# Order of work where a linear-attention kernel passes from its attention phase to its FFN phase

### Which function is being tuned?

```python
x = x + attn(layernorm(x), Wq, Wk, Wv, Wo, Wa, ba)
x = x + ffn(layernorm(x), CB, SCB, bias)

def attn(x, ...):            # 16 heads of 64
    q, k = elu(x @ Wq) + 1, elu(x @ Wk) + 1
    v, a = x @ Wv, sigmoid(x @ Wa + ba + 2.0)
    # for every position t:
    S = a[t] * S + outer(k[t], v[t]);  z = a[t] * z + k[t]
    out[t] = (q[t] @ S) / (q[t] @ z + 1e-6)
    return out @ Wo
def ffn(x, CB, SCB, bias):
    return (x @ CB.T) * (SCB / 127.0) + bias
```

### Which lines change?

SyncE issues the FFN weights' loads right behind those of chunk 2's rows, ahead of two groups of stores. GpSimd makes chunk 0's inverse deviation before it scales the weights. VectorE makes chunk 0's residual and deviation, then the scale, and then normalises the last attention output. ScalarE issues the loads of chunk 3's rows before it splits the FFN weights, and the wait for all attention stores stands at chunk NC - 2's loads. VectorE splits chunk 0's turned columns ahead of chunk 1's transposition and chunk 3's rows.

```diff
--- before.py
+++ after.py
@@ -539,6 +539,7 @@
                     for h in range(2):
                         sp.wait_ge(oT_lo_ready[h], 1)
                     load_attn(sp, 2, 0)
+                    ffn_weights()
                 if exists(i - 2):
                     store_rows(1, i - 2, one[-2])
                 if b == 1 and exists(i):
@@ -562,8 +563,6 @@
                     load(1, 1)
                 if exists(i - 1):
                     store_rows(0, i - 1, one[-1])
-                if isinstance(i, int) and i == NC:
-                    ffn_weights()
                 if isinstance(i, int) and i == NC - 4:
                     output_weights(0)
                 if isinstance(i, int) and i == NC - 2:
@@ -657,11 +656,11 @@
                         made = pool.tensor_tensor(x4[:, kt, :, :], x4[:, kt, :, :], norm_b[:, 1, :, :], ALU.mult)
                     made.then_inc(xT_normal, 1)
                 if isinstance(i, int) and i == NC:
+                    inverse_deviation2(1)
                     pool.wait_ge(wf_loaded, 16 * KT)
                     pool.wait_ge(scaled, 1)
                     for kt in range(KT):
                         pool.tensor_tensor(raw_wf[kt], raw_wf[kt], scale, ALU.mult).then_inc(wf_scaled, 1)
-                    inverse_deviation2(1)
 
             def step2(i, _, b):
                 if exists(i):
@@ -861,8 +860,6 @@
 
                 if exists(i + 1):
                     rows_hi(r64[1], one[-1], 1 - b)
-                if isinstance(i, int) and i == 1:
-                    ffn_weights_hi()
                 if isinstance(i, int) and i == 2:
                     turned_hi(1, 0)
                 elif exists(i - 2):
@@ -875,12 +872,14 @@
                     if not isinstance(i, int):
                         ahead = act.snap(ahead)
                         act.compute_val(ahead)
-                    if isinstance(i, int) and i == 1:
+                    if isinstance(i, int) and i == NC - 4:
                         for r in range(2):
                             act.wait_ge(attn_stored[r], 64 * NC)
                     for r in range(2):
                         act.wait_ge(oT_lo_ready[r], one[0])
                     load_attn(act, ahead, b)
+                if isinstance(i, int) and i == 1:
+                    ffn_weights_hi()
                 if isinstance(i, int) and i == NC:
                     act.wait_ge(F_ready, NC - 2)
                     turned_hi(2, 1 - b)
@@ -1199,11 +1198,11 @@
                     if exists(i - r) and exists(i + 1 - r):
                         carried_on(r)
                 if isinstance(i, int) and i == NC + 1:
-                    normalised(1)
+                    residual(1, 16, 0)
+                    residual_deviation(1)
                     dve.wait_ge(scale_loaded, 16)
                     nc.vector.tensor_scalar(scale, scale, 1.0 / 127.0, None, ALU.mult).then_inc(scaled, 1)
-                    residual(1, 16, 0)
-                    residual_deviation(1)
+                    normalised(1)
 
             steps(dve, step, -1, NC + 2)
 
@@ -1220,6 +1219,8 @@
 
                 if exists(i - 1):
                     residual_normal(one[-1], 1 - b)
+                if isinstance(i, int) and i == 2:
+                    turned_lo(1, 0)
                 if exists(i - 2) and exists(i):
                     dve.wait_ge(x1n_ready, one[-1])
                     if exists(i - 4):
@@ -1228,9 +1229,7 @@
                                         x1n[1 - b].rearrange("p (b f x) -> p x b f", f=SQ, x=4)).then_inc(x1t_ready, 1)
                 if exists(i + 1):
                     rows_lo(one[1], 1 - b)
-                if isinstance(i, int) and i == 2:
-                    turned_lo(1, 0)
-                elif exists(i - 2) and exists(i - 1):
+                if exists(i - 3) and exists(i - 1):
                     dve.wait_ge(fT_hi_ready, one[-2])
                     nc.vector.tensor_tensor(fT_lo[b], fT_in[b], fT_hi[b].bitcast(fp32), ALU.subtract)\
                         .then_inc(fT_lo_ready, 1)
```

### What did one profiled run look like?

One profiled execution on the slowest core, in us unless ns is written; L12 is line 12 of the kernel. 1 busy time (PEld: TensorE's weight loads), 2 busy tenths in 40 slices (PEclk: granted clock), 3 DMA queues, 4 the chain that ended last, 5 costly groups with the idle time before them and its releaser, 6 DMA issues.

```text
span 1981.0 us, 69665 instructions
## 1 busy us (share of the span) xinstructions
PE 1943.0 (98%) x26926; PEld 1693.1 (85%) x26926; DVE 1652.1 (83%) x2918; ACT 691.2 (35%) x1288; POOL 389.6 (20%) x368
## 2 busy tenths in 40 slices
PE   7999999999999999999999999999979999999998
PEld 6888888888889888888888898888758888888886
DVE  7788888888888888888888888888867777777776
ACT  5333343334333433343334333433412222222221
POOL 3222222232222223322222232222010000000000
PEclk9999999999999999999999999999989999999999
DMA  7333343444344444443344444335457777777775
GB/s 214 88 92 97 98 116 95 109 106 109 94 99 99 110 100 107 106 104 96 97 107 102 109 105 107 96 96 133 107 143 192 193 195 194 191 193 193 194 192 142
DMA packets 604995, 253.66 MB, mean 128 GB/s; under 512 B 433056, under 2 KB 547232, under 8 KB 604960
## 3 DMA queue, kind: packets, MB, share of 16 engines
q1 hardware_dynamic: 569824, 221.20, 44.5%
q10 hardware_dynamic: 35136, 32.00, 5.8%
HBM read 184.84 MB, written 68.22 MB: 128 GB/s over the span
## 4 chain that ended last, share of the span: by engine, by line
PE 93%; DVE 2%; DMA 2%; SPq 1%; issue 1%; POOL 1%; ACT 0%; DVEq 0%; POOLq 0%
PE G L1330 53%; PE DS L1288 16%; PE NUM L1288 8%; PE NUM L1399 4%; PE SC L1452 3%; PE DS L1431 3%; PE NUM L1413 3%; PE SC L1278 2%; PE DS L1472 1%; DVE w_lo L922 0%; DMA out_rows<-xt 0%; DMA x_cols<-D 0%; DMA qT<-in_CBT 0%; SPq L431 0%; DMA norm_rows<-moments 0%
## 5 line engine op out<-in xcount | busy, mean ns | idle before, releaser
L1330 PE MATMUL G<-w_hi,xT_hi 128*128 128x512 f32 x1024 | 407.1, 398 | 1.3 <-DVE w_lo L922 1.3
L1330 PE MATMUL G<-w_lo,xT_hi 128*128 128x512 f32 x1024 | 399.9, 391 | 0.0
L1330 PE MATMUL G<-w_hi,xT_lo 128*128 128x512 f32 x1024 | 398.8, 389 | 0.0
L743 ACT ACTIVATE relu_t<-G 128x512 f32<-128x512 f32 x256 | 153.4, 599 | 454.0 <-PE G L1330 450.6
L1330 PE MATMUL G<-xT_hi,w_hi 128*128 128x256 f32 x1024 | 290.2, 283 | 0.2 <-DVE w_lo L922 0.2
L1330 PE MATMUL G<-xT_lo,w_hi 128*128 128x256 f32 x1024 | 289.8, 283 | 0.0
L1330 PE MATMUL G<-xT_hi,w_lo 128*128 128x256 f32 x1024 | 289.7, 283 | 0.0
L1330 PEld LDWEIGHTS G<-w_hi,xT_hi 128*128 128x128 f32 x1024 | 192.4, 188 | 43.1 <-DVE xT_lo L915 1.4
L1330 PEld LDWEIGHTS G<-w_hi,xT_lo 128*128 128x128 f32 x1024 | 192.3, 188 | 41.6
L1330 PEld LDWEIGHTS G<-w_lo,xT_hi 128*128 128x128 f32 x1024 | 192.6, 188 | 35.6
L1288 PE MATMUL DS<-w_hi 128*128 128x512 f32 x512 | 200.5, 392 | 0.5 <-issue 0.5
(11 more groups left out here) (137 smaller groups left out, 3610.8 us busy)
## 6 DMA issues: line engine op xcount, KB each, us to landing
abc<-decay_rows SPq DMA_DIRECT2D x256, 128.0 KB, 3.2
pbc<-product_rows SPq DMA_DIRECT2D x256, 128.0 KB, 3.1
attn_cols<-attn SPq DMA_DIRECT2D x512, 64.0 KB, 2.2
at_rows<-attn_cols ACTq DMA_DIRECT2D x244, 128.0 KB, 3.2
xt<-in_x SPq DMA_DIRECT2D x64, 256.0 KB, 3.0
x_in<-in_x SPq DMA_DIRECT2D x64, 256.0 KB, 2.9
out_rows<-xt SPq DMA_DIRECT2D x64, 256.0 KB, 3.0
xT_in<-in_xT SPq DMA_DIRECT2D x31, 512.0 KB, 4.5
```

Of the source, the lines that this page charges most:

```text
L743: act.activation(relu_t[buffer][:, :], bank[:, :], ACT.Relu)
L1330: made = nc.tensor.matmul(to, lhs, rhs, start=(n == 0), stop=(n == len(passes) - 1))
```

### How long did it take before?

| | |
|---|---|
| median of three executions | 1980.44 us (1977.69 to 1982.33) |
| profiled execution: time, span | 1982.77 us, 1981.0 us |
| TensorE (PE) busy | 1943.0 us, 98% of the span |
| VectorE (DVE) busy | 1652.1 us, 83% |
| ScalarE (ACT), GpSimd (POOL) busy | 691.2 us, 389.6 us |
| granted TensorE clock, mean | 0.994 |
| DMA | 253.66 MB, mean 128 GB/s |

### Did it help?

| | before | after |
|---|---|---|
| median of six executions | 1980.10 us (1977.69 to 1982.33) | 1971.45 us (1970.64 to 1972.78) |
| profiled execution: time, span | 1982.77 us, 1981.0 us | 1971.88 us, 1970.1 us |

The account below looks back on a forecast made before the run. TensorE was taken to bound both phases except in the passage, where it waits 12.0 us. 9 to 11 of the wait, plus 2 clock, plus 1 smaller waits, less 1: about 12.3 us, giving 1968.0 us (1964.5 to 1973.0).

Parts of the forecast that it names:

- What bounds the kernel there: In the passage, TensorE stands 12.0 us for chunk 0's normalised rows, held by the scale's load (5.35 us) and weights' scaling (5 us).
- The wait left at the store: Last attention-output transposition waits for its delayed store until 1443.5 to 1446 us; TensorE then waits 1 to 3 us, not 12.0.
- The low clock: Behind TensorE's 12.0 us wait, ten matmuls run at granted clock 0.60; this goes, giving about 2 us.
- The smaller waits: Smaller waits, not specified further, were to give 1 us of the forecast gain.
- The round trip of chunk 1's rows through HBM: Chunk 1's transposition ends later against TensorE than before, so its round trip through HBM may cost about 1 us.
- The strongest way to no gain: Delayed store lands after about 3.5 MB, near 1453; TensorE waits 10 us, loses its clock again; kernel about 1979 us.

### Why was the prediction right, and where its sizes were off?

The kernel took 1971.45 us where 1968.0 (1964.5 to 1973.0) was predicted. The direction and the place were right, the gain was 8.65 us and not 12.3.

**Main cause.** The passage shortened because two things changed together. The loads of the FFN weights go ahead of eight stores of the attention output, and VectorE makes chunk 0's residual, and with it the scale, ahead of the last transposition, which has to wait for one of those stores. TensorE's wait for chunk 0's normalised rows fell from 12.01 to 4.89 us and the stretch from chunk 1's output product to chunk 0's FFN product from 21.4 to 12.9 us. Neither piece does it by itself. With VectorE's order put back alone the stretch was 19.9 us and the kernel only 1.6 us faster than before, which its interval does not tell from nothing; with the weights' loads put back alone it was 15.9 us and the gain 3.6 us; with the weights' loads moved alone 18.5 us and 3.3 us; with the residual and the inverse deviation moved alone there was no gain (1977.89 us beside 1977.27). So out of the whole change VectorE's order is worth 7.0 us of the stretch and the weights' place 3.0 us.

A third piece has a part. The early loads of chunk 3's rows are worth 1.25 us of the stretch when they are put back alone. Where the weights' loads are late, these loads and the earlier split of chunk 0's columns together are worth 4.0 us (19.9 us without them, 15.9 with them). The earlier split and GpSimd's new order were not put back alone out of the whole change, and what each is worth there stays open.

**What bounds the kernel there** (TensorE stands for chunk 0's normalised rows, which hang on the scale's load and the scaling of the weights): right. Both waits are gone from that path in the trace after: the inverse deviation is done at 1438.96 us, 2.8 us ahead of the end of chunk 1's product.

**The wait left at the store** was to be 1 to 3 us of TensorE's 12.0 and measured 4.89. This is the term that was mis-sized, and it makes most of the error: 9 to 11 us were promised and 7.12 came. The store was expected to land between 0.7 us ahead of the end of chunk 1's product and 1.8 us behind it; it landed 3.1 us behind (1444.90 against 1441.80). The last of the four store transfers was issued by 1439.03 us and took 5.84 us to land behind the weights' traffic, where it took at most 2.8 us in the kernel before. Two groups of loads cause this. With the weights' loads ahead of it, but chunk 3's rows loaded late, the same store took 4.57 us (with chunk 3's loads alone put back) and 4.32 us (with the weights' loads alone moved); the last 1.3 to 1.5 us came with chunk 3's rows, whose early loads ScalarE issues while the store is on its way. The prediction counted the weights' 1.5 MB ahead of the store and not these 0.5 MB beside it. With chunk 3's loads late the store landed 1.8 and 2.4 us behind chunk 1's product, at and a little beyond the upper end of what was expected. Another 0.46 us came from the normalisation itself, 1.01 us long instead of 0.55 beside GpSimd's scaling.

**The low clock** was to vanish whole, 2 us, and gave back 1.07. After 4.9 us of idleness the granted clock was at the lower level as well, only for 2.7 us of the product instead of 4.4.

**The smaller waits** (1 us expected) gave 0.32. **The round trip of chunk 1's rows through HBM**, reckoned as a loss of 1 us, cost 0.15 us at most: the split of these rows ended at 1462.85 us and their FFN product began at 1463.00, right behind the work before it. It has no slack left, though. The sum as measured: 7.12 + 1.07 + 0.32 = 8.51 us.

**The strongest way to no gain** (the delayed store lands only near 1453 us, after all the traffic) did not come about, but its direction was right, by 1.3 us beyond the upper end of what the forecast allowed the store.

**A step argued after the result fell too.** The store's wait looked like all that was left. With the last normalisation moved behind the split of the weights, TensorE no longer waited for chunk 0's rows, yet it stood 3.98 us at chunk 0's FFN product and 1.1 us at chunk 1's, and 1.7 us went to the lower clock in the product between; chunk 1's FFN product began as long after chunk 1's output product as it does with the change (21.21 us against 21.20). Several paths hold the passage now: the round trip of chunk 1's rows, which has no slack in the kernel after, and VectorE's own work, whose split of chunk 0's columns ended there 1.1 us ahead of its use (1453.62 against 1454.69 us). Which of them is best cut first stays open.

### What carries over to other kernels?

Where an engine with a fixed order serves both the end of one phase and the start of the next, look for the instruction that waits for a store to empty its buffer, and put what the next phase needs ahead of it. Moving a load ahead of stores moves the stores' landing too: reckon the traffic that it puts in front of them, and that which another engine issues beside them, and ask who waits for them. Read such an experiment one round later than the wait that it removes, as a wait can be gone from its place and be whole at the next.

### What did the runs show of the hardware?

- VectorE and GpSimd slow each other. VectorE's split of two blocks from SBUF (L959) took 1.28 us by itself in the kernel after, and beside GpSimd's scaling of the weights 2.35 us in three experiments and 3.42 us in a fourth; the scaling of two blocks took 2.50 us in the kernel after and 3.40 to 3.44 us beside such a split in four experiments. The residual, one of whose inputs is in PSUM, took 0.68 to 0.69 us in every trace, also where it ran beside the scaling (with the weights' loads put back, at 1448.62 us). The Trainium skill, "SBUF — State Buffer", section "Who interferes with whom", says that the two engines share one pair of ports, which is locked for one of them at a time, and that a VectorE instruction with two inputs in SBUF contends with a GpSimd instruction that reads SBUF. By that rule the pairs above are the ones that should collide, and the traces agree. Chunk 0's normalisation reads one block from SBUF and took 1.01 and 1.47 us beside GpSimd instead of 0.55; the same section names its kind of instruction, the `tensor_scalar`, among those that can take the shared pair in a two-port mode, if their operands meet the conditions. In which mode it ran no run here shows.
- A store of 64 KB took 2.2 us to land in the median of the kernel. The four that the last transposition waits for took 2.2 to 2.8 us in the kernel before, 3.4 to 4.6 us in two kernels that issue 1.5 MB of loads ahead of them from the same engine (the scale, four weight blocks, the bias), and 5.3 to 6.2 us in three that also issue the 0.5 MB of chunk 3's rows beside them from ScalarE.
- TensorE's granted clock was at the lower level when it came back from idleness of 4.9 us, as from 12.0 us. After 4.0 us of idleness in one experiment the clock was still full for the first three matmuls and then at the lower level for about eight.
